# A decoder of two post-norm layers: identity products added to TensorE's waits in the last two attentions

### What does this kernel compute?

```python
# "d": self attention, 16 heads, head dim 8, value dim 64, no mask
cp = leaky_relu(x @ Wc + bc); q, k, v = split(cp)
attn = softmax(q k^T / sqrt(8)); proj = leaky_relu((attn v) @ Wo + bo)
x = layernorm(x + (x + proj))
# "e": cross attention on ctx, causal mask, 16 heads of 8
Q = x @ Wq.T + bq; K = ctx @ Wk.T + bk; V = ctx @ Wv.T + bv
x = layernorm(x + (softmax(causal(Q K^T / sqrt(8))) V) @ Wo.T + bo)
# "f": ffn with ternary weights
h = bitlinear(x, w_fc) + gate * (x @ v.T @ fast_b.T @ u.T)
x = layernorm(x + bitlinear(relu(h)**2, w_proj))
```

### What does the change do?

A helper issues n products of the bf16 identity (weights) by the identity repeated four times (512 columns) into `O`, which holds nothing that is read at these places. Nobody waits for these products; they stand in TensorE's stream. "d" gets 12 before its stack wait, 2 before each unit's wait from the third unit on, 14 before the wait for the transferred maxima and 14 after the last projection; "e" gets 14, 1, 14 and 14.

```diff
+AWAKE_STACK, AWAKE_UNIT, AWAKE_ROW, AWAKE_END = {"d": 12, "e": 14}, {"d": 2, "e": 1}, 14, 14
...
+        def keep_awake(pe, n):
+
+            for _ in range(n):
+                pe.matmul(O[:].rearrange("p c n -> p (c n)"), identb[:, :],
+                          identb[:, :].unsqueeze(1).broadcast_to([P, 4, P]), start=True, stop=True,
+                          skip_group_check=True)
...
                 if wide:
                     ffn.low_rank(pe, A[:, 0, :])
+                    keep_awake(pe, AWAKE_STACK[tag])
                     pe.wait_ge(stack_in, 2 * PAIRED_IN + ONES_IN)
                     pe.wait_ge(v_done, NV)
                 else:
                     ffn.turn(pe, 0, Zc[:, :])
+                    keep_awake(pe, AWAKE_STACK[tag])
                     pe.wait_ge(stack_in, PAIRED_IN)
...
                     if u >= 2:
+                        keep_awake(pe, AWAKE_UNIT[tag])
                         pe.wait_ge(max_done, u - 1)
...
+                keep_awake(pe, AWAKE_ROW)
                 pe.wait_ge(mrow, 32)
...
                     mm.then_inc(out_full, 1)
+                    keep_awake(pe, AWAKE_END)
```

### What did one profiled run look like?

The page is one execution under the profiler, slowest core; times in us unless marked ns, Lnnn a source line. Parts: engine busy times, 40 slices in busy tenths (PEclk is TensorE's granted clock), DMA queues, the critical chain, the costliest instruction groups (busy, mean ns, idle before and its releaser), DMA issues. The chain is left out here.

```text
span 568.1 us, 9702 instructions; the slowest of 8 cores (562.1 to 568.1 us)
## 1 busy us (share of the span) xinstructions
PE 422.4 (74%) x3445; PEld 242.7 (43%) x3467; DVE 345.9 (61%) x716; ACT 242.1 (43%) x475; POOL 195.7 (34%) x236
## 2 busy tenths in 40 slices
PE   4205666787979999999999499999979545845753
PEld 2103334343334443443334387887858222531232
DVE  0303887788776777777552369989884566338022
ACT  0125575636658577754557134334323003400420
POOL 3145666723421622312000149988860100010000
PEclk9755576769989999999999699999989755975587
DMA  7376343738224222032000180211110110101000
GB/s 170 89 217 202 123 122 95 181 87 262 64 74 123 70 74 83 19 87 66 31 1 2 33 241 18 55 40 45 51 47 20 34 33 2 35 8 28 1 1 10
DMA packets 40129, 41.79 MB, mean 74 GB/s; under 512 B 4390, under 2 KB 33432, under 8 KB 39698
## 3 DMA queue, kind: packets, MB, share of 16 engines
q1 hardware_dynamic: 37986, 38.32, 24.6%
q10 hardware_dynamic: 2096, 2.85, 1.6%
HBM read 33.21 MB, written 6.69 MB: 70 GB/s over the span
## 5 line engine op out<-in xcount | busy, mean ns | idle before, releaser
L1149 DVE TENSOR_REDUCE m_mx<-m_ring 128x2 f32<-128x512 f32 x128 | 81.9, 685 | 32.2 <-PE m_ring L1300 30.9
L1044 ACT ACTIVATE m_E<-m_Sc 128x1024 f32<-128x1024 f32 x64 | 62.0, 1022 | 35.3 <-PE m_Sc L1328 35.1
L425 PE MATMUL c_L<-held_c_phi,c_xT 128*128 128x128 f32 x512 | 62.3, 275 | 0.7 <-ACT c_xT L301 0.7
L425 PEld LDWEIGHTS c_L<-held_c_phi,c_xT 128*128 128x128 f32 x512 | 61.0, 192 | 3.5 <-ACT c_xT L301 1.1
L322 ACT ACTIVATE c_E<-c_L 128x1024 f32<-128x1024 f32 x32 | 32.8, 1024 | 50.2 <-PE c_L L434 48.2
L359 DVE TENSOR_REDUCE c_M<-c_L 128x128 bf16<-128x1024 f32 x32 | 38.7, 1209 | 15.1 <-PE c_L L425 15.1
L989 ACT ACTIVATE m_W<-m_W,m_bs 128x128 f32<-128x128 f32 (+1 forms) x128 | 46.1, 445 | 2.8 <-POOL m_W L907 2.8
L284 POOL TENSOR_TENSOR c_half_sum<-c_E 128x512 f32<-128x512 f32 x32 | 40.5, 1266 | 15.8 <-ACT c_E L322 14.1
L1300 PE MATMUL m_ring<-m_maskq,held_identb 128*128 128x512 bf16 x128 | 40.5, 399 | 0.0
L907 POOL TENSOR_TENSOR m_W<-m_W,m_future 128x1024 f32<-128x1024 f32 x16 | 37.4, 2356 | 8.1 <-DMA m_W<-gates_g_dram 8.1
L1328 PE MATMUL m_Sc<-m_maskk,held_identb 128*128 128x512 bf16 x106 | 33.8, 383 | 3.5 <-issue 3.5
(11 more groups left out here) (300 smaller groups left out, 799.5 us busy)
## 6 DMA issues: line engine op xcount, KB each, us to landing
m_W<-gates_g_dram SPq DMA_DIRECT2D x8, 1024.0 KB, 7.9
m_b_parts<-m_bparts SPq DMA_DIRECT2D x16, 256.0 KB, 3.6
c_We<-in_c_W SPq DMA_DIRECT2D x16, 256.0 KB, 2.7
m_bq<-m_b_parts SPq DMA_DIRECT2D x32, 96.0 KB
m_bk<-m_b_parts SPq DMA_DIRECT2D x32, 96.0 KB
m_a_parts<-m_aparts SPq DMA_DIRECT2D x32, 64.0 KB
m_aq<-m_a_parts SPq DMA_DIRECT2D x32, 48.0 KB
m_ak<-m_a_parts SPq DMA_DIRECT2D x32, 48.0 KB
```

What stands on the lines that cost most here:

```text
L425: mm = pe.matmul(L[:, u % RING, b, :], xT[:, b, tt * P:(tt + 1) * P], phi[:, c * P:(c + 1) * P], start=b % 4 == 0, stop=True, skip_group_c ...
L1044: act.activation(E[:, (2 * g + kt) % 4, :, :], Sc[:, i, :].rearrange("p (j q) -> p j q", j=GJ), ACT.Exp, scale=SCALE).then_inc(pair_free[i ...
L1149: dve.tensor_reduce(mx[:, qt, col:col + 2], src.rearrange("p (c k) -> p c k", c=2), AX.X, ALU.max).then_inc(done, 1)
```

### What were the times without the change?

| what | value |
|---|---|
| the profiled execution's own time | 569.95 us |
| its span (core 2, the slowest; others from 562.1) | 568.1 us |
| TensorE matmul busy | 422.4 us, 74% |
| VectorE busy | 345.9 us, 61% |
| ScalarE busy | 242.1 us, 43% |
| GpSimd busy | 195.7 us, 34% |
| mean granted TensorE clock, core 2 | 0.842 |
| granted clock, 440 to 445 us and 445 to 450 us | 0.85 and 0.50 |
| granted clock, 460 to 480 us (each stretch of 5 us) | 0.50 |
| granted clock, 480 to 485 us and 485 to 505 us | 0.89 and 1.00 |
| granted clock, 505 to 535 us (each stretch of 5 us) | 0.50 |
| granted clock, 535 to 540 us and 540 to 545 us | 0.59 and 1.00 |
| granted clock, 550 to 555 us and 555 to 560 us | 0.50 and 0.88 |
| TensorE idle before the first product of the block "e" and of the ffn (layer norms and block changes) | 5.51 and 4.43 us |
| TensorE idle before the first scores of "e" (wait for the stacks) | 7.01 us |

### Did it help?

Change in run time: -1.1%.

The changed kernel took 569.44 us in the median of five runs (568.06 to 570.64), against 575.18 us before; the ratio is 0.9889, with a 95% interval of 0.9839 to 0.9938. The profiled execution took 570.28 us, with a span of 568.4 us on its slowest core. In some executions the cores of one die, or of both, ran at a lower granted clock and took longer; the ratios and the mean spans leave these out, the medians do not.

What follows compares the result with a forecast made beforehand. The prediction took TensorE's order and its clock to bound the tail. Gains of 9.1 us less costs of 4.6 us made 4.5 us less: 570.5 us, between 564 and 577, with 0.81 on a change within 2%.

Steps and rivals of the forecast that it cites:

- Late stacks in "d": Before the stacks of "d", TensorE idle only 1.26 us: twelve products started at half clock take about 4 us, 2.7 late.
- The wait for the row of maxima in "d": Fourteen products at full clock take 3.8 us where this wait is 3.01 us: 0.8 us late.
- Values of "d": First scores and values of "d", between 474.5 and 482 us: 2.5 us gained if the clock holds.
- its start, maxima and values: In "e", if the clock holds: first products gain 0.8 us, maxima 1.3, exponentials and values after 531.2 us 2.5.
- the row: Maxima's wait of "e", 2.16 us, after turned weights 0.5 us faster: fourteen products of 3.8 us end 1.1 late.
- the 1.3: Maxima of "e", where VectorE idles 2.3 us for the large reductions: 1.3 us gained if the clock holds.
- The ffn: The ffn's eight products of 3.69 us about halve if the clock holds: 2.0 us gained.
- The sum: Over the tail: gains of 9.1 us and costs of 4.6 us, together 4.5 us less.

Runs made afterwards that it cites:

- a second comparison: The changed kernel once more, no edit, on a chip shared with 25 runs of the kernel before: 570.89 us, ratio 0.9936.

### Why was the prediction right, and where it missed?

**The outcome and its main cause.** The forecast was 570.5 us and a change within 2%; the kernel took 569.44 us, 5.7 less than before, and 3.7 less in a second comparison (ratio 0.9936, 0.9905 to 0.9967). The cause of the gain is TensorE's granted clock in "e" and the ffn, where the added products keep it up. Their blocks went from 45.1 to 41.6 us and from 10.5 to 8.8 us in means over eight cores. Three runs show it. With the products only 32 columns wide, instructions and places the same, the clock was 0.50 in the same stretches as before and "e" and the ffn took 44.9 and 10.5 us. With the products inside "d" alone they took 44.5 and 10.6 us and the whole kernel was as slow as before (1.0006, 0.9982 to 1.0029). With the products inside "d" left out and all others kept, they took 42.5 and 8.9 us, and "d" 62.3. Against the gain stand 2.2 us that "d" loses to the products' own time (62.3 to 64.5). The Trainium skill, "TensorE: Matmul & The Clock Gate", section "What's actually happening", says that the throttled state is the default and that activity releases it, with 1.2 and 2.4 GHz as the two levels; the stretches of 0.50 and 1.00 here agree.

**Late stacks in "d".** Forecast: twelve products, begun at half clock, make the first scores 2.7 us late. Measured: 3.1. With those twelve left out the first scores came at 16.55 us again instead of 19.64, and the time from the start of "d" to the end fell from some 115 to 113.2 us, although the ffn took 0.8 us longer. Right in mechanism and near in size.

**The wait for the row of maxima in "d".** Forecast: fourteen at full clock take 3.8 us, 0.8 too long. Measured: 1.4 late, for another reason. One product costs 0.216 us at full clock, not 0.27, so fourteen (3.19 us) fit, and with the twelve before the stacks left out they did on seven of eight cores: 3.40 us from the turned maxima to the second scores (5.03 on the eighth, 3.60 in the mean), against 3.61 before. In the changed kernel the clock fell as they began or among them, on every core. This step of the forecast failed, near as its number came: it took the clock to hold once it was up. Core 1 of the changed kernel shows it. The stretches are the units, TensorE's idle time behind them, and two stretches of the fourteen products; the column before the last two is the clock:

```profile
458.90:467.00 8.10, 6.36 (x45) 1.68 (x44) 7.49 (x7) 0.00 (x0) 0.00 (x0) 1.00 0.00 0
467.00:468.70 1.70, 0.00 (x0) 0.00 (x0) 1.70 (x3) 0.00 (x0) 0.00 (x0) 1.00 0.00 0
468.70:471.00 2.30, 2.29 (x8) 0.99 (x9) 2.13 (x6) 0.37 (x1) 0.00 (x0) 0.61 0.01 1
471.00:473.70 2.70, 2.70 (x10) 0.88 (x7) 2.56 (x5) 0.00 (x0) 0.00 (x0) 0.70 0.03 8
```

The clock was 1.00 through the units and through 1.7 us of idling, and fell while TensorE was already working again.

**Values of "d".** Forecast: 2.5 us less; measured 2.1, so "d" as a whole lost 2.2 us, where the forecast's terms made 1.0. With the twelve before the stacks left out the clock fell again behind the second scores on six of eight cores, and the values gained only 0.8 us (20.46 to 19.63).

**"e".** Forecast: 0.8, 1.3 and 2.5 us less for its start, maxima and values, 1.1 more for the row. Measured: 0.4, 1.1 and 2.3 less, 0.4 more. That the 1.3 came near is in part luck, as it is an average of two cases: in the changed kernel's profile the eight maxima took 8.7 us on four cores and 10.4 to 10.7 on the other four, against 10.7 before. The Trainium skill, "TensorE: Matmul & The Clock Gate", section "What's actually happening", says that the point of the change of clock differs between runs of the same kernel, as the monitor that sets the clock runs free of it. The cores of one program differ here too, but no run here sets the monitor's phase, so this explanation is argued, not shown.

**The ffn.** Forecast: 2.0 us less; measured 1.7, since two of the eight cores began at full clock and lost it within its products (9.6 us instead of 8.5).

**The sum.** Forecast 9.1 us of gain and 4.6 of cost, 4.5 net. The blocks show 7.6 us of gain, 0.2 more in the maxima of "d", and 4.8 of cost: 3.0 net. (575.18 less 4.5 is 570.7; the forecast says 570.5.) The measured median is lower still by 2.7 us, which the blocks that the change touches don't hold, so part of the agreement of the first median is luck. I put it down to the scatter of the slowest core, which is argued and not shown: the kernel with narrow products, whose blocks gained 0.1 us, also came out 2.5 us faster.

### What carries over to other kernels?

Work that only keeps TensorE busy pays where the wait is longer than the work and clock-bound products follow; here the same work ahead of a wait of 1.26 us cost 3.1 us. The products ahead of the layer norms stood in waits of 5.5 us (before "e") and 4.4 us (before the ffn), longer than fourteen of them at full clock (3.19 us), and the first of these waits ended no later than before (11.85 us from the values of "d" to the start of "e", 11.86 before). No run tells how much of the gain of "e" and the ffn belongs to them and how much to those inside "e". Size each such group by its price at half clock as well (0.427 us for one product here, against 0.216), since the clock can be down when it starts. Where the slowest of many cores scatters by more than the effect, compare blocks in means over all cores and add a control that has the instructions without their work.

### What did the runs show of the hardware that I had not expected?

- The clock fell at times during dense work that followed a short wait: after 1.7 us of idling (above), and, with the twelve before the stacks of "d" left out, after 3.19 us of uninterrupted products and the second scores of "d", so that the first sixteen value products took 1.93 us.
- The same fourteen products before the stacks of "e" cost 3.19 us on one core and 4.82 on its neighbour, and the core with the slower ones had the faster "e" (40.3 against 43.2 us on cores 1 and 0): there the clock was up when the scores began, after 2.22 us of idling, and on the other core it was not, after 4.49.
- The length of such a wait did not decide it. Half clock followed 2.27 us of idling on one core and full clock 2.83 us on another. What sets the moment of the fall stays open.
